# A metaformer block and a recurrence on one core: weights in two DMA groups, another order of work at the last tiles, and ten warm rounds instead of eleven

## The chip, the cores and the metric

The kernel runs on one core of a Trainium2 chip. The metric is the device time of one execution in microseconds; of a set of runs the median is taken.

## The reference

The input `x` is (4, 128, 128, 128) float32. Layer one normalises over channels and applies a convolution-like token block twice (once on the transposed image; both give the same value for each token, so it is computed once and doubled); layer two is a recurrence over 64 steps. Cut to what matters:

```python
t  = ln(t)*g0+b0;  y1 = ln(t)*g1+b1
t  = t + (sigmoid(y1)*y1) @ W_out.T
wht = (ln(t)*g2+b2) @ W_whiten.T
k  = square(relu(wht @ W_key.T));  kv = k @ W_value.T
t  = t + sigmoid(wht @ W_recep.T) * kv          # x' = x + 2t
# second layer, on tokens of x'
Wx = ln(x') @ W.T;  Wx = (Wx-mean)*rsqrt(var+eps)*gamma + beta   # mean, var over all tokens
def step(y, wx_t): return sigmoid(wx_t + y @ V.T)                # 64 sequential steps
out = x' + ys
```

## The kernel before

**Phase 1.** The tokens are cut into NT = 128 tiles of N = 512 columns (4 blocks of 128). A software pipeline (`phase1`) runs on all engines at once: in step m each engine does stage 0 for tile m, stage 1 for tile m-1, and so on up to stage 10. The first 15 steps and the last ones are written out, and the middle is a loop of 4 steps a pass. On every engine instructions run in the order in which `step` writes them. The stages of the end of a tile that matter here are:

- VectorE: `rkv` (receptance times value); GpSimd: `xp` = rkv + xt, the tile of x'; TensorE: `turn(p_xp, xp)`, the transposes from which VectorE takes the statistics "e" (`ste`, `mv_b`); TensorE: `p_wx = wf_T.T @ xp`.
- GpSimd raises the variances to -1/2 (`rs_b`, one such pair of instructions for each tile: `veps_b`, then `pow`). VectorE transposes 32x32 blocks of it (`rs_turn`), SyncE stores that to DRAM (`rs_rows`) and loads it back as rows that are broadcast over the partitions (`rs_bc`), and VectorE multiplies `p_wx` by them, which gives `wx`, and takes `bn_stats` of it.
- For the last LATE = 2 tiles the way through DRAM is replaced: the powers are spread as diagonal matrices (`late_diag`, identity times a column) and TensorE multiplies them with a matrix of ones to obtain the row (`late_row`).

Tiles are stored to DRAM as `x_prime` and `w_x`; the last TAIL = 12 steps of w_x are loaded back early into the buffer `tail`. A wait of one instruction holds everything behind it in its engine's queue.

**Between the phases.** `bn_aggr` combines the statistics, GpSimd takes one power, and VectorE makes `bn_scale` and `bn_bias`.

**Phase 2.** The recurrence is run for 1024 columns at once: the 64 steps of a token sequence follow each other, and each chunk of tokens starts from an approximate state. This state comes from WARM = 11 rounds over the last steps of w_x, the first of which takes `sigmoid(wx*scale + bias)` (state zero). A round or a step is, for each of G = 4 groups of 256 columns: TensorE `v_y` (V times the state), VectorE `argument` (plus the scaled w_x), ScalarE sigmoid. In a step in REDO (17 of the 64) w_x isn't loaded back but made again from x' by two matmuls more, after TensorE has spread the row of powers (`spread`) and VectorE has multiplied (`scaled`). GpSimd adds the state to x' for the steps 0 to 61 in turn, two instructions a step, and after each step SyncE issues its store; VectorE adds for step 62, and step 63 is summed on TensorE and copied by ScalarE. At the end VectorE compares the state of the last warm round's chunk with the true one; if they differ a sequential path would run.

The order of the last stores is written out:

```python
for s in list(range(L - 3)) + [L - 2, L - 1, L - 3]:
    if s == L - 1:
        sp.wait_ge(end_act, G + TPS)
    elif s == L - 2:
        sp.wait_ge(added_dve, TPS)
    else:
        sp.wait_ge(added, TPS * (s + 1))
```

## Time and profile before

| | us |
|---|---|
| median of 3 runs | 1530.81 |
| lowest and highest run | 1530.36, 1532.79 |
| profiled execution, its own time | 1528.93 |
| span of the profiled execution | 1527.1 |
| TensorE busy in the span | 1484.6 (97%) |
| VectorE, ScalarE, GpSimd busy | 1348.1, 1341.1, 1134.0 |

The span runs from the first to the last event on the core; the profiled execution's own time is 1.83 us longer. Times in the rows below are microseconds from the start of the span. Busy shares are means over stages with different limits, so each stage has to be read by itself.

### The profile page before, as it was taken

What the parts mean: (1) busy time and instruction counts of PE and PEld (TensorE: products, weight loads), DVE (VectorE), ACT (ScalarE), POOL (GpSimd) and SP (SyncE); (2) the same over time, 40 slices, a digit from 0 to 9 for tenths busy, and PEclk for the clock granted to TensorE, in tenths of its full rate; (3) what the DMA queues carried; (4) which work ended last, traced back from release to release, by engine and by line L of the source; (5) the groups of instructions that cost most, each with busy time, mean ns of one, the idle gap of its engine ahead of it and who ended that gap; (6) DMA issues with size and microseconds to landing.
All of it is one profiled execution on the core that took longest, in us unless ns stands there. A gap on an engine that the chain in (4) does not pass through costs nothing.

```text
span 1527.1 us, 33289 instructions
## 1 busy us (share of the span) xinstructions
PE 1484.6 (97%) x6573; PEld 1023.4 (67%) x6573; DVE 1348.1 (88%) x5715; ACT 1341.1 (88%) x2747; POOL 1134.0 (74%) x1070
## 2 busy tenths in 40 slices
PE   4999999999999999999999999999999999799998
PEld 3666666666666666666666666666666666377775
DVE  6899999999999999999999999999999996696457
ACT  4999999999999999999999999999999996486556
POOL 7777777777777777777777777777777773359987
PEclk6999999999999999999999999999999999899999
DMA  3455555455555545544555555666665554589998
GB/s 105 129 158 166 165 157 153 154 157 165 165 151 157 154 157 165 165 156 152 157 155 165 165 157 171 210 212 214 220 207 163 184 177 146 192 341 418 419 415 353
DMA packets 126949, 296.73 MB, mean 194 GB/s; under 512 B 21620, under 2 KB 21748, under 8 KB 126904
## 3 DMA queue, kind: packets, MB, share of 16 engines
q1 hardware_dynamic: 126184, 295.39, 58.3%
q10 hardware_dynamic: 720, 0.86, 0.2%
q14 instruction: 31, 0.25, 0.1%
q8 instruction: 14, 0.23, 0.1%
HBM read 194.98 MB, written 101.20 MB: 194 GB/s over the span
## 4 chain that ended last, share of the span: by engine, by line
PE 93%; DVE 3%; issue 1%; DMA 1%; POOL 1%; ACT 0%; ACTq 0%; SPq 0%; DVEq 0%; POOLq 0%
PE bank L433 28%; PE bank L412 11%; PE bank L417 10%; PE bank L419 10%; PE bank L418 10%; PE bank L424 7%; PE bank L485 7%; PE bank L517 6%; PE bank L544 2%; PE bank L545 2%; DVE bank L762 1%; PE bank L529 1%; DVE ahead L804 0%; DMA value_T<-in_value 0%; DMA arena<-rs_rows 0%
## 5 line engine op out<-in xcount | busy, mean ns | idle before, releaser
L433 PE MATMUL bank<-arena,value_T 128*128 128x512 f32 x1024 | 481.4, 592 | 0.4 <-DVE arena L725 0.4
L1003 POOL TENSOR_TENSOR arena<-arena,ln_rows 128x512 f32<-128x512 f32 x128 | 165.0, 1289 | 231.3 <-ACT arena L865 231.3
L417 PE MATMUL bank<-y_hi,key_lo 128*128 128x512 f32 x512 | 324.0, 633 | 0.0
L585 DVE BATCH_NORM_STATS2 st<-arena 128x6 f32<-128x128 f32 x1536 | 317.1, 273 | 6.5 <-POOL arena L1006 4.5
L433 PEld LDWEIGHTS bank<-arena,value_T 128*128 128x128 f32 x1024 | 183.9, 190 | 134.0 <-issue 122.6
L412 PE MATMUL bank<-ident,arena 128*128 128x128 f32 x1536 | 233.7, 275 | 9.6 <-ACT arena L872 8.0
L865 ACT ACTIVATE arena<-arena,shift,rs_a 128x128 f32<-128x128 f32 x512 | 209.9, 482 | 14.1 <-DVE shift L654 11.9
L1019 POOL TENSOR_TENSOR rs_b<-veps_b,neg_half 128x8 f32<-128x8 f32 x130 | 214.2, 1648 | 10.3 <-POOL veps_b L1011 0.2
L412 PEld LDWEIGHTS bank<-ident,arena 128*128 128x128 f32 x1536 | 188.5, 143 | 47.3 <-ACT arena L872 14.8
L872 ACT ACTIVATE arena<-arena,shift,rs_a 128x128 f32<-128x128 f32 x512 | 210.1, 483 | 4.4 <-DVE shift L668 4.4
L990 POOL TENSOR_TENSOR rs_a<-veps_a,neg_half 128x8 f32<-128x8 f32 x121 | 198.3, 1639 | 13.8 <-POOL veps_a L986 6.6
L419 PE MATMUL bank<-y_hi,key_hi 128*128 128x512 f32 x512 | 202.0, 395 | 0.0
L418 PE MATMUL bank<-y_lo,key_hi 128*128 128x512 f32 x512 | 201.6, 394 | 0.0
L1006 POOL TENSOR_TENSOR arena<-arena,ln_rows 128x512 f32<-128x512 f32 x128 | 164.9, 1289 | 10.1
L997 POOL TENSOR_TENSOR arena<-arena 128x512 f32<-128x512 f32 x128 | 164.1, 1282 | 6.3 <-PE bank L485 4.1
L585 DVE BATCH_NORM_STATS2 ste<-bank 128x6 f32<-128x128 f32 x512 | 114.1, 285 | 42.5 <-PE bank L412 39.2
L856 ACT ACTIVATE y_hi<-arena 128x512 fp32r<-128x512 f32 x128 | 80.8, 632 | 74.7 <-issue 52.4
L424 PEld LDWEIGHTS bank<-small_T,arena 128*128 128x128 f32 x1024 | 136.2, 194 | 15.0 <-ACT arena L893 4.3
L424 PE MATMUL bank<-small_T,arena 128*128 128x128 f32 x1024 | 138.0, 279 | 2.7 <-ACT arena L893 2.6
L418 PEld LDWEIGHTS bank<-y_lo,key_hi 128*128 128x128 f32 x512 | 98.2, 192 | 60.8 <-issue 60.3
L417 PEld LDWEIGHTS bank<-y_hi,key_lo 128*128 128x128 f32 x512 | 97.7, 191 | 60.9 <-issue 60.4
L485 PE MATMUL bank<-arena,wf_T 128*128 128x512 f32 x254 | 130.6, 596 | 2.3 <-DVE arena L644 2.3
(169 smaller groups left out, 3068.4 us busy)
## 6 DMA issues: line engine op xcount, KB each, us to landing
arena<-rs_rows SPq DMA_DIRECT2D x130, 512.0 KB, 4.9
arena<-in_x_t SPq DMA_DIRECT2D x128, 256.0 KB, 4.8
arena<-in_x_c SPq DMA_DIRECT2D x128, 256.0 KB, 5.2
x_prime<-arena SPq DMA_DIRECT2D x128, 256.0 KB, 2.0
w_x<-arena SPq DMA_DIRECT2D x128, 256.0 KB, 5.0
ahead<-x_prime SPq DMA_DIRECT2D x40, 512.0 KB, 6.3
out<-ahead SPq DMA_DIRECT2D x40, 512.0 KB, 7.3
arena<-x_prime SPq DMA_DIRECT2D x24, 512.0 KB, 8.3
```

The lines of the kernel that those rows point to most:

```text
L412: mm = pe.transpose(bank[:, j * C:(j + 1) * C], tile[:, j * C:(j + 1) * C], ident[:, :])
L417: pe.matmul(bank, lo, m_hi, start=True, stop=False)
L418: pe.matmul(bank, hi, m_lo, start=False, stop=False)
L419: return pe.matmul(bank, hi, m_hi, start=False, stop=True)
L424: mm = pe.matmul(bank[:, j * C:(j + 1) * C], tile[:, j * C:(j + 1) * C], weights, start=True, stop=True)
L433: return pe.matmul(p_kv[:, :], value_T[:, j * C:(j + 1) * C], hid[j], start=(j == 0), stop=(j == HB - 1))
L485: pe.matmul(p_wx[:, :], wf_T[:, :], xp[n6 % 2], start=True, stop=True).then_inc(wx_mm, 1)
L585: s_ = dve.bn_stats(st[k][:, 6 * j:6 * j + 6], tile[:, j * C:(j + 1) * C])
L865: s_ = act.activation(xn[:, j * C:(j + 1) * C], x_tok[n0 % 2][:, j * C:(j + 1) * C], ACT.Identity, bias=shift0[:, j:j + 1], scale=rs_a[n0 ...
L872: s_ = act.activation(u[:, j * C:(j + 1) * C], t0[n1 % 2][:, j * C:(j + 1) * C], ACT.Identity, bias=shift1[:, j:j + 1], scale=rs_a[(n1 + P ...
L990: pool.tensor_tensor(rs_a[n0 % 2][:, :], veps_a[:, :], neg_half[:, :], ALU.pow).then_inc(rs_a_ok, 1)
L1019: pool.tensor_tensor(rs_b[:, 0:2 * BLK], veps_b[:, :], neg_half[:, :], ALU.pow).then_inc(rs_b_ok, 1)
```

## The change

It has these parts.

- **Prologue.** The five weight loads keep their order on ScalarE's queue, but count on two semaphores: `weights_in` for `small_T`, `key_raw` and `whiten`, and `vecs_in` for `vecs` and `value_T`. TensorE's first products wait for the first group alone; VectorE waits for the second before it multiplies by g2. The rounding of the key and receptance products to fp32r (`prepare_halves`, four instructions) moves from VectorE in step 2 to ScalarE at the end of its step 1; VectorE keeps the two rests (`prepare_rests`) and makes them one step later.
- **Last tiles.** The w_x product of tile 126 goes into another bank and waits no more for VectorE's `wx` of tile 125. VectorE's multiplication and statistics of tile 125 move from inside the pipeline to behind it. GpSimd adds `xp` of tile 127 before it takes the powers of the last but one tile. ScalarE makes the first of the two diagonal matrices. `ones` and `center` are no longer buffers of their own: they lie in tiles of `hid`, and GpSimd sets `ones` at the end of the pipeline. The two subtractions `rse_split` on GpSimd move behind the batch statistics. TensorE's transpose of wf_T waits for another semaphore, and a product of V with a column of -1/2 comes behind it.
- **Rounds.** WARM is 10 and the first round starts from states of 1/2: V times 1/2 is put into a bias of its own (`first_bias`), one instruction for `beta_half` and one for `first_bias`. TAIL is 13; REDO starts at step 18 and ends at 50, where it was 19 to 51 (17 steps either way).

```diff
-    WARM, TAIL = 11, 12
+    WARM, TAIL = 10, 13
-    REDO = list(range(SLOTS + 1, L - TAIL, 2))
+    REDO = list(range(SLOTS, L - TAIL, 2))
...
-        late_wx, late_diag, late_row, late_mm = [xn, xg], [u, gate], [p_u, p_t1], [p_wx, p_hb]
+        late_wx, late_diag, late_row, late_mm = [xn, xg], [u, gate], [p_u, p_t1], [p_hc, p_hb]
...
-                    if is_tile(base, n6, NT - 1):
+                    if is_tile(base, n6, NT - 2):
+                        pe.wait_ge(relu_ok[1], NT)
+                        pe.matmul(late_mm[0][:, :], wf_T[:, :], xp[(NT - 2) % 2], start=True, stop=True).then_inc(wx_mm, 1)
+                    elif is_tile(base, n6, NT - 1):
...
-            pe.wait_ge(weights_in, 16 * 5)
+            pe.wait_ge(weights_in, 16 * 3)
...
+            pe.wait_ge(drain_set, 2)
             for k in range(LATE):
-                pe.wait_ge(late_diag_ok, k + 1)
-                pe.matmul(late_row[k][:, :], ones[:, :], late_diag[k], start=True, stop=True).then_inc(late_row_mm, 1)
+                pe.wait_ge((late_first, late_diag_ok)[k], 1)
+                pe.matmul(late_row[k][:, :], ones, late_diag[k], start=True, stop=True).then_inc(late_row_mm, 1)
...
+            pe.matmul(banks[6][:, 0:1], V_T, neg_half[:, 0:1], start=True, stop=True).then_inc(wf_turned, 1)
...
-            def prepare_halves():
-                dve.wait_ge(pe_prep, 2)
...
+            def prepare_rests():
+                dve.wait_ge(halves, 4)
+                dve.tensor_tensor(key_lo[:, :], p_hc[:, :], key_hi[:, :].bitcast(f32), ALU.subtract).then_inc(halves, 1)
+                dve.tensor_tensor(rec_lo[:, :], p_wx[:, 0:C], rec_hi[:, :].bitcast(f32), ALU.subtract).then_inc(halves, 1)
...
+            def prepare_halves():
+                act.wait_ge(pe_prep, 2)
+                act.activation(hid_bias[:, :], p_kv[:, 0:HB + 1], ACT.Copy).then_inc(halves, 1)
+                act.activation(tanh_half[:, :], p_kv[:, HB:HB + 1], ACT.Copy, scale=0.5).then_inc(halves, 1)
+                act.activation(key_hi[:, :], p_hc[:, :], ACT.Copy).then_inc(halves, 1)
+                act.activation(rec_hi[:, :], p_wx[:, 0:C], ACT.Copy).then_inc(halves, 1)
...
+            dve.wait_ge(wf_turned, 2)
+            dve.tensor_tensor(beta_half[:, :], beta, banks[6][:, 0:1], ALU.subtract).then_inc(bn_dve, 1)
...
+            act.wait_ge(rs_b_ok, NT + PAIR_B - LATE + 1)
+            for j in range(BLK):
+                d = act.activation(late_diag[0][:, j * C:(j + 1) * C], ident[:, :], ACT.Copy, scale=late_rs(0)[:, j:j + 1])
+            d.then_inc(late_first, 1)
```

How the order moves at the last tiles is shown on two engines. On VectorE, from the last `rs_turn` (tile 129 of the powers, which holds the "e" power of tile 125) to the first statistics of tile 127 and on to the batch's, it stood so before:

```order
L725 SCALAR_TENSOR_TENSOR arena<-arena,bank5 128x512 [waits xp_ok,kv_mm]
L644 TENSOR_TENSOR arena<-bank7,arena 128x512 [waits wx_stored1,bn_ok,rows_in1,wx_mm]
L647 BN_STATS bn_parts<-arena 128x6 [waits wx_ok]
L585 BN_STATS ste<-bank6 128x6 [waits aggre_ok,xp_tr]
L585 BN_STATS ste<-bank6 128x6 x3
L591 BN_AGGR mv_b<-ste 128x2 [waits statse_ok,var_b]
L591 BN_AGGR mv_b<-ste 128x2 x3
L647 BN_STATS bn_parts<-arena 128x6 [waits wx_ok]
L735 TENSOR_SCALAR arena<-ident,rs_b 128x128 [waits rs_b_ok]
L735 TENSOR_SCALAR arena<-ident,rs_b 128x128 x3
L735 TENSOR_SCALAR arena<-ident,rs_b 128x128 [waits rs_b_ok]
L735 TENSOR_SCALAR arena<-ident,rs_b 128x128 x3
```

The same place of VectorE after the change:

```order
L727 SCALAR_TENSOR_TENSOR arena<-arena,bank5 128x512 [waits xp_ok,kv_mm]
L649 BN_STATS bn_parts<-arena 128x6 [waits wx_ok]
L592 BN_STATS ste<-bank6 128x6 [waits aggre_ok,xp_tr]
L592 BN_STATS ste<-bank6 128x6 x3
L598 BN_AGGR mv_b<-ste 128x2 [waits statse_ok,var_b]
L598 BN_AGGR mv_b<-ste 128x2 x3
L738 TENSOR_TENSOR arena<-bank7,arena 128x512 [waits wx_stored1,rows_in1,wx_mm]
L740 BN_STATS bn_parts<-arena 128x6 [waits wx_ok]
L743 TENSOR_SCALAR arena<-ident,rs_b 128x128 [waits rs_b_ok]
L743 TENSOR_SCALAR arena<-ident,rs_b 128x128 x3
L750 TENSOR_TENSOR arena<-arena,bank0 128x512 [waits wx_stored0,late_row_mm,late_wx_ok]
L752 BN_STATS bn_parts<-arena 128x6 [waits wx_ok]
```

The product and the statistics of tile 125 (bank7) stood ahead of the statistics "e" of tile 127 (`ste`); now they stand behind them, and one set of four diagonal blocks (TENSOR_SCALAR from `ident`) is gone from this engine.

On GpSimd, from `xp` of tile 126 to the batch's power, the order before was:

```order
L997 TENSOR_TENSOR arena<-arena 128x512 [waits wx_mm,xp_stored0,xp_tr,xt_ok,rkv_ok]
L1011 TENSOR_TENSOR veps_b<-mv_b,eps_b 128x8 [waits rs_b_ok,aggre_ok,aggr2_ok]
L1016 TENSOR_TENSOR rs_b<-veps_b,neg_half 128x4 [waits turned,var_b]
L997 TENSOR_TENSOR arena<-arena 128x512 [waits wx_mm,xp_stored1,xp_tr,xt_ok,rkv_ok]
L1011 TENSOR_TENSOR veps_b<-mv_b,eps_b 128x8 [waits rs_b_ok,aggre_ok,aggr2_ok]
L1016 TENSOR_TENSOR rs_b<-veps_b,neg_half 128x4 [waits turned,var_b]
L1031 TENSOR_TENSOR y2_hi<-ln0_rows,y2_hi 17x512 [waits rse_cut,rs_b_ok]
L1031 TENSOR_TENSOR y2_lo<-ln0_rows,y2_lo 17x512 [waits rse_split,rse_cut]
L1035 TENSOR_TENSOR bn_small<-bn_small,neg_half 128x1 [waits bn_dve,rse_split]
```

And after the change:

```order
L1036 TENSOR_TENSOR arena<-arena 128x512 [waits wx_mm,xp_stored0,xp_tr,xt_ok,rkv_ok]
L1036 TENSOR_TENSOR arena<-arena 128x512 [waits wx_mm,xp_stored1,xp_tr,xt_ok,rkv_ok]
L997 TENSOR_TENSOR veps_b<-mv_b,eps_b 128x8 [waits rs_b_ok,aggre_ok,aggr2_ok]
L1002 TENSOR_TENSOR rs_b<-veps_b,neg_half 128x4 [waits turned,var_b]
L997 TENSOR_TENSOR veps_b<-mv_b,eps_b 128x8 [waits rs_b_ok,aggre_ok,aggr2_ok]
L1002 TENSOR_TENSOR rs_b<-veps_b,neg_half 128x4 [waits turned,var_b]
L1054 MEMSET arena 128x128 [waits kv_mm]
L1063 TENSOR_TENSOR bn_small<-bn_small,neg_half 128x1 [waits bn_dve]
```

The two sums of x' (tiles 126 and 127) now stand together ahead of both powers, the setting of `ones` (MEMSET arena) is new, and the two subtractions on 17 rows have gone behind what is shown.

## Rows read from the trace of the kernel before

**Rows 1.** The page, part 4: shares of the chain by engine.

```profile
PE 93%; DVE 3%; issue 1%; DMA 1%; POOL 1%; ACT 0%; ACTq 0%; SPq 0%; DVEq 0%; POOLq 0%
```

**Rows 2.** Windows: length, engines' busy us, granted TensorE clock, DMA share, GB/s.

```profile
50.00:1260.00 1210.00, 1210.00 (x5474) 828.85 (x5475) 1139.43 (x5093) 1138.65 (x2312) 917.15 (x857) 1.00 0.54 168
1319.00:1322.00 3.00, 2.59 (x3) 1.17 (x4) 2.81 (x13) 0.51 (x1) 0.57 (x2) 0.50 0.78 304
1326.00:1331.14 5.14, 1.97 (x3) 0.41 (x2) 3.30 (x9) 0.28 (x2) 0.55 (x1) 0.50 0.76 241
1331.14:1336.00 4.86, 4.12 (x10) 3.30 (x11) 1.79 (x4) 3.50 (x7) 0.40 (x1) 0.50 0.93 328
1388.00:1492.40 104.40, 104.13 (x443) 79.98 (x443) 51.55 (x137) 61.61 (x138) 94.10 (x76) 1.00 1.03 417
```

**Rows 3.** DMA issues of the first 20 us: size, us to landing.

```profile
arena<-in_whiten ACTq DMA_DIRECT2D x1, 64.0 KB, 5.4
```

**Rows 4.** Timeline, the prologue: start, duration, engine, line, operation, idle before.

```profile
1.68 0.45 ACTq L840 DMA_DIRECT2D arena<-in_whiten  x1
...
8.06 0.80 PE L495 MATMUL bank<-small_T,center 128*128 128x128 f32 x2 [8.06 <-DMA value_T<-in_value]
...
16.20 0.68 DVE L621 CAST key_hi<-bank 128x512 fp32r<-128x512 f32 x1
...
18.89 0.78 ACT L893 ACTIVATE arena<-bank,vecs 128x512 f32<-128x512 f32 x1 [1.21 <-PE bank L412]
...
20.96 1.65 ACT L865 ACTIVATE arena<-arena,shift,rs_a 128x128 f32<-128x128 f32 x4 [1.30 <-DVE shift L654]
```

**Rows 5.** Timeline, the last tiles up to the first warm round.

```profile
1313.95 0.69 DVE L725 SCALAR_TENSOR_TENSOR arena<-arena,bank 128x512 f32<-128x512 f32 x1 [0.26 <-PE bank L433]
...
1315.09 1.26 POOL L997 TENSOR_TENSOR arena<-arena 128x512 f32<-128x512 f32 x1
...
1316.41 0.66 PE L412 MATMUL bank<-ident,arena 128*128 128x128 f32 x4 [1.64 <-POOL arena L997]
...
1318.57 0.69 DVE L644 TENSOR_TENSOR arena<-bank,arena 128x512 f32<-128x512 f32 x1 [3.93 <-DMA arena<-rs_rows]
...
1319.78 0.87 DVE L585 BATCH_NORM_STATS2 ste<-bank 128x6 f32<-128x128 f32 x4
...
1321.63 1.02 POOL L1016 TENSOR_TENSOR rs_b<-veps_b,neg_half 128x4 f32<-128x4 f32 x1
...
1321.71 3.95 DVE L735 TENSOR_SCALAR arena<-ident,rs_b 128x128 f32<-128x128 f32 x8
...
1325.72 2.04 PE L511 MATMUL bank<-arena,ones 128*128 128x512 f32 x2 [1.90 <-DVE arena L735]
...
1327.86 0.69 DVE L742 TENSOR_TENSOR arena<-arena,bank 128x512 f32<-128x512 f32 x1 [0.87 <-PE bank L511]
```

**Rows 6.** Line 735, the diagonal blocks: duration ns min/median/max.

```profile
L735 DVE TENSOR_SCALAR arena<-ident,rs_b x8: 269/278/1382, 1321.7 to 1325.4; 128x128 f32<-128x128 f32 x8
```

**Rows 7.** Timeline, sigmoids of the batch's first use and of two warm rounds.

```profile
1331.14 2.07 ACT L914 ACTIVATE zero_warm<-tail,bn_bias,bn_scale 128x256 f32<-128x256 f32 x4 [2.85 <-DVE bn_bias L757]
...
1338.81 1.70 ACT L919 ACTIVATE zero_warm<-bank,bn_bias 128x256 f32<-128x256 f32 x4 [0.15 <-DVE bank L762]
...
1340.67 1.70 ACT L919 ACTIVATE zero_warm<-bank,bn_bias 128x256 f32<-128x256 f32 x4 [0.15 <-DVE bank L762]
```

**Rows 8.** Timeline, GpSimd's sums in phase 2, VectorE's last steps, the last stores.

```profile
1434.03 5.14 POOL L1046 TENSOR_TENSOR arena<-arena 128x512 f32<-128x512 f32 x4 [0.61 <-ACT arena L919]
...
1492.43 21.47 DVE L762 SCALAR_TENSOR_TENSOR bank<-tail,bn_scale,bank 128x256 f32<-128x256 f32 x48 [3.60 <-PE bank L517]
...
1498.89 19.69 POOL L1046 TENSOR_TENSOR ahead<-ahead,tail 128x512 f32<-128x512 f32 x16
...
1519.76 2.11 SPq L378 DMA_DIRECT2D out<-ahead  x3
```

**Rows 9.** Line 804, VectorE's sum of step 62: duration ns min/median/max.

```profile
L804 DVE TENSOR_TENSOR ahead<-ahead,tail x2: 676/3001/5326, 1513.8 to 1519.1; 128x512 f32<-128x512 f32 x2
```

More of the change, by code:

```diff
@@ L104, in metaformer_kernel @@
         key_raw, key_wT, key_g = hid[3], hid[1], hid[2]
+        ones = hid[1][:, 0:C]
+        center = hid[0][:, C:2 * C]
         whiten, rec_wT, rec_g = xt[3][:, 0:C], hid[0][:, 0:C], xt[2][:, 0:C]
@@ L121, in metaformer_kernel @@
         bn_bias = sb("bn_bias", 1)
+        beta_half, first_bias = sb("beta_half", 1), sb("first_bias", 1)
         table_first = sb("table_first", 1)
@@ L655, in step @@
                                              op0=ALU.mult, op1=ALU.mult).then_inc(shift0_ok, 1)
+                if first(base, n3):
+                    prepare_rests()
                 if live(base, n3):
@@ L914, in _ @@
                 act.activation(warm_y[g], group(wx_step(L - WARM), g), ACT.Sigmoid,
-                               bias=bn_bias[:, 0:1], scale=bn_scale[:, 0:1]).then_inc(y_ok[g], 1)
+                               bias=first_bias[:, 0:1], scale=bn_scale[:, 0:1]).then_inc(y_ok[g], 1)
+            act.wait_ge(bn_ready, 2)
             def state(g, dst, count):
@@ L957, in _ @@
             pool.memset(neg_half[:, :], -0.5).then_inc(pool_prep, 1)
-            pool.memset(ones[:, :], 1.0).then_inc(pool_prep, 1)
             pool.memset(eps_a[:, 0:BLK], EPS0).then_inc(pool_prep, 1)
@@ L966, in _, with powers_b @@
                 pool.memset(zero_warm[:, g * (1 + CH):g * (1 + CH) + 1], 0.0).then_inc(pool_prep, 1)
+            def powers_b(base, n):
+                wait(pool, aggr_ok["2"], upto(base, n + 1))
+                wait(pool, aggr_ok["e"], base + n - PAIR_B + 1)
+                wait(pool, rs_b_ok, base + n)
+                pool.tensor_tensor(veps_b[:, :], variances(mv_b), eps_b[:, :], ALU.add).then_inc(var_b, 1)
+                wait(pool, var_b, base + n + 1)
+                if isinstance(base, int) and base + n >= NT + PAIR_B - LATE:
+                    k = base + n - NT - PAIR_B + LATE
+                    wait(pool, turned, NT + PAIR_B - LATE)
+                    pool.tensor_tensor(late_rs(k), veps_b[:, BLK:2 * BLK], neg_half[:, 0:BLK], ALU.pow).then_inc(rs_b_ok, 1)
+                else:
+                    wait(pool, turned, base + n)
+                    pool.tensor_tensor(rs_b[:, 0:2 * BLK], veps_b[:, :], neg_half[:, :], ALU.pow).then_inc(rs_b_ok, 1)
             def step(base, m):
@@ L1028, in _ @@
+            pool.wait_ge(wf_scaled, 1)
             for t in range(TPS):
```

113 lines of the change are left out of this document (54 added, 59 removed).

## The prediction, made before the changed kernel ran

> **What bounds the kernel now.** I read the chain that ended last first, because it says which engine to follow: 93% of it is TensorE [rows 1]. Then the windows, since such a share is a mean over stages. From 50 to 1260 us TensorE is busy for all 1210.00 us at the full granted clock while VectorE and ScalarE have slack [rows 2]: this stage, nearly 80% of the time, is bound by matmuls, and the change touches none of them. So only its edges and phase 2 are left. In the edges I read the timeline, where the reader should look for the bracket that says how long an engine sat idle and for whom.
>
> Three places stand out. At the start TensorE's first product waits until 8.06 us for a weight that it doesn't use, value_T [rows 4]. At the last tiles VectorE sits idle 3.93 us for the rows that come back from DRAM, until 1318.57, and behind this one instruction stand the statistics of tile 127, GpSimd's last power (1321.63), eight diagonal blocks (3.95 us), a product of ones (1325.72) and the last multiplication (1327.86) [rows 5]; the first warm round starts at 1331.14 [rows 7]. In phase 2 TensorE is busy 104.13 of 104.40 us between 1388 and 1492.4 while the DMA engines are at 1.03 of their share [rows 2], and the end hangs on three last stores, issued from 1519.76 [rows 8].
>
> **The prologue.** The load of whiten, the last of the first group, is issued at 1.68 and lands 5.4 us later, at 7.08 [rows 3, 4]. TensorE starts its products at 7.12 instead of 8.06, 0.94 us earlier, and what VectorE does with them follows. The rounding to fp32r leaves VectorE (key_hi alone takes 0.68 us there [rows 4]) and its next statistics move up; they then wait for GpSimd, whose own chain has moved by the same 0.94. On ScalarE four instructions are added behind the first gate, which ended at 19.67 and will end at 18.73. Their cost there isn't in the trace; from below it is the 0.68 us of key_hi, from above about 1.65, which four 128x128 activations take [rows 4]. I take 1.3, so ScalarE is free at 20.03, where the next normalisation started at 20.96 [rows 4]. So of 0.94 us about 0.9 comes through here. The rests on VectorE come right behind (20.05 to 21.0) and stand ahead of t1 of tile 0, whose product would be ready at 20.9: 0.1 us more is lost. I take a gain of 0.75 us; its bounds are 0 (if a later wait of the fill that doesn't move takes over) and 0.94.
>
> **The last tiles.** I lay the new order along the old clock, without the shift from the prologue.
>
> - rkv of tile 127 ends at 1314.64. GpSimd's xp started at 1315.09 behind a power; now it starts at 1314.70 and ends at 1315.96 (it takes 1.26) [rows 5]. TensorE's transposes (0.66) end at 1316.66, and VectorE isn't stuck now: the statistics start at 1316.7 instead of 1319.78, and the last power follows them by 1.85 us as before (1319.78 to 1321.63), at 1318.55 [rows 5]. GpSimd has done the power before it (1.02) by 1317.3. So the last power ends at 1319.57, 3.1 us earlier. The setting of ones follows; I estimate 0.2 for it, a small part of the 1.26 of an instruction on four times the columns.
> - The rows from DRAM are what stays: nothing ahead of them moves, they land for 1318.57. VectorE's product (0.69) and statistics of tile 125 then end at 1319.87, nearly together with the power, so this wait is now beside the other chain, not ahead of it.
> - ScalarE makes the first diagonal (4 blocks, 1.65 us by the nearest row [rows 4]) from 1317.35 to 1319.0, beside the wait, then copies both late products. These are ready early, as they wait for no VectorE result: two products right behind the transposes.
> - VectorE makes four blocks instead of eight. A block takes 0.27 us, but the longest took 1.38 [rows 6], while a GpSimd subtraction ran beside it. These subtractions are now elsewhere: 1.0 us, until 1320.9, for 3.95.
> - The first row product starts at 1319.8 when ones is set, the second when the diagonal is there. Each takes 2.04 at the half clock (0.50 was granted from 1319 to 1322 [rows 2]; 2.04 is the row at 1325.72 [rows 5]) and about half, 1.1, at the full one. Which it will be depends on how busy the engine was before; it now has two more products before 1319. At the full clock the second multiplication starts at 1322.35, as VectorE does the first one and its statistics from 1320.95 (0.69 each). At the half clock the second row follows the first back to back and ends some 1.7 us behind it, and the multiplication starts at 1323.55.
> - It started at 1327.86, and 3.28 us after it the first sigmoid started [rows 5, 7]. beta_half lies under GpSimd's power, and first_bias takes the place of bn_bias. So the gain is 5.5 or 4.3 us. I take 4.8.
>
> The product of V and the transpose of wf_T come behind the second row and are over, at half clock too, 1 us before VectorE asks for beta_half. The moved subtractions run beside warm rounds, whose VectorE instructions read one operand from PSUM; the cost if that cover fails is two instructions of GpSimd, at most 1.26 us each by its 128x512 row [rows 5], and GpSimd's first sum comes only ten rounds later.
>
> **The rounds.** A warm round takes 1.86 us (1338.81 to 1340.67 [rows 7]); one is gone. One fast step moves from the front to the back, where it takes 21.47/12 = 1.79 [rows 8]: another 0.07. The price comes at the end. GpSimd needs 19.69/8 = 2.46 us for the two sums of a step. It catches up with the states at 1434.03 [rows 8], and falls behind by 2.46 - 1.79 = 0.67 us in each fast step of the tail. There were 10 of them for GpSimd (52 to 61), now there are 11. VectorE's sum of step 62 takes 0.68 us by itself, but the first half took 5.33 [rows 9]: it started at 1513.80 and ended only when GpSimd had ended at 1518.58. So the store of step 62, issued at 1519.76, waits for GpSimd's last sum, and this one ends 0.67 us later against the states. The store of step 63 waits for ScalarE instead, so from 0 to 0.67 of it reaches the end. I take 0.5: the rounds give 1.93 - 0.5 = 1.4 us. The Trainium skill (SBUF — State Buffer, "SBUF: two separate sides") says that VectorE and GpSimd share a pair of ports under an exclusive lock, also for a VectorE instruction with two SBUF inputs against a GpSimd one that reads SBUF, and that the loser blocks fully. By that rule all of the 0.67 would come through and the rounds would give 1.26. The trace agrees, with the 5.33 us against 0.68.
>
> Phase 2 loads one w_x fewer (0.5 MB), which was moved into the stage at 0.54 DMA share [rows 2]. There it is hidden, as TensorE leaves no gap; without that cover it would be 1.25 us at 417 GB/s.
>
> **Sum.** 0.75 + 4.8 + 1.4 = 6.95 us. The profiled execution took 1528.93, which makes 1522.0. It lies 1.9 us below the median of the runs, 1530.81; from that the sum gives 1523.9. I give 1523.8.
>
> **Rivals.**
>
> - *Half the gain at the last tiles.* A wait that I place beside the chain ends last after all: the rows from DRAM, TensorE at the half clock for late products and rows alike, or the setting of ones. For it: four events end between 1319.0 and 1319.9 in my working, and each was read from another order. Against it: VectorE's stall ends at 1318.57 whatever happens, and four blocks less are certain. The drain then gives 2.5, in all 4.65: 1526.2.
> - *The clock takes the round back.* The granted clock was 0.50 from 1331.14 to 1336, with TensorE busy only 1.97 of the 5.14 us ahead of it [rows 2], and this idle gap stays. A round at the half clock costs nearly twice 1.86. If the half clock lasts a round longer here, and another 1.5 us is lost so in the fill, the two cost 3.1: 1526.9. The trace has no row against it, but it can also turn out the other way.
> - *The end by GpSimd.* As above with the port rule and no slack at the stores: 1524.1, within the range.
> - *Slower.* Two buffers of the pool are gone and tail is larger, so every later buffer has another address. If the loop of phase 1 took 0.06 us more for each of its 120 tiles it would cost 7 us and cancel everything; above that the kernel is slower. Nothing in the rows speaks for it: the instructions and their shapes are the same and TensorE has no waits there. 1532 or more.
> - *No effect.* The prologue's gain is lost in the fill and the drain gives only the rivals' 2.5 with the clock against it: 1529.
>
> **Chances.** Forecast 0.66 (1521.3 to 1525.2), half drain 0.16, clock 0.10, no effect 0.05, slower 0.03. A measurement of this kernel can tell about 0.2%, 3.06 us, from no change, so faster means under 1527.75. The first two cases and nearly all of the third lie there: faster 0.91, same 0.06, slower 0.03. The range goes from the best bounds (0.94 + 5.5 + 1.93 = 8.4 below the median, 1522.4, and a microsecond below for the spread of the runs) to the clock case: 1521.3 to 1527.2.
>
> **What would show it.** Right: TensorE's first product at about 7.1; the first gate, at 18.89 before, 0.9 us earlier, and the middle stage 0.75 us earlier; GpSimd's last late power 3 us earlier against the row load's landing; the first warm sigmoid at about 1325.6 in the span, 5.5 us earlier in all; first sum of GpSimd 1.9 us nearer to it; the last store later by up to 0.7 against the last state. Wrong: idle time of TensorE in the middle stage; late row products that start long after 1320; VectorE waiting for loads in phase 2; a half clock in warm rounds longer than 5 us.

## The result, and the profile after

| | before | after |
|---|---|---|
| median of the runs on one chip, us | 1531.80 (1530.36 to 1533.05, 4 runs) | 1517.80 (1517.27 to 1518.35, 4 runs) |
| ratio, 95% interval | | 0.9910 (0.9898 to 0.9922) |
| profiled execution, us | 1528.93 | 1518.35 |
| its span, us | 1527.1 | 1516.5 |

The gain is 14.0 us where 7 to 8 were forecast, and 1517.8 lies below the range. The two profiled executions are only 10.6 us apart. So two things are to be found: what the forecast left out of these 10.6, and what a single pair of traces doesn't show.

The chain that ended last reads as before, TensorE 93% [rows 1]:

```profile
PE 93%; DVE 3%; DMA 1%; POOL 1%; issue 1%; ACT 1%; ACTq 0%; SPq 0%; DVEq 0%; POOLq 0%
```

The windows of after (length, busy us of the five engines, granted clock, DMA share, GB/s), to be laid beside [rows 2]:

```profile
50.00:1250.00 1200.00, 1200.00 (x5426) 821.53 (x5425) 1130.69 (x5054) 1129.20 (x2293) 908.70 (x850) 1.00 0.54 169
1260.00:1270.00 10.00, 9.08 (x44) 6.46 (x43) 5.84 (x30) 7.72 (x17) 6.01 (x6) 1.00 0.44 152
1310.00:1313.00 3.00, 1.42 (x6) 0.49 (x5) 1.34 (x3) 0.28 (x1) 1.53 (x3) 1.00 0.41 111
1322.46:1327.30 4.84, 4.09 (x10) 3.32 (x11) 1.80 (x5) 3.50 (x7) 2.92 (x3) 0.50 0.77 280
```

The middle is full as before, and the first warm round runs at the half clock as before. New is the second row, which the prediction had no eye for. The same ten microseconds in the trace of before:

```profile
1260.00:1270.00 10.00, 6.89 (x23) 4.50 (x22) 5.36 (x27) 5.78 (x13) 4.17 (x4) 0.83 0.49 159
```

My window of before ended at 1260. Just behind it TensorE stood idle for 3.11 us. VectorE had taken the last branch of its loop over tiles, of 28 passes, at 1246.0, and was in the second of the steps that are written out behind the loop; I call this place the exit of the loop. The branch in the trace of before (count; ns min/median/max; first and last start), and the timeline:

```profile
L180 DVEq COMPARE_BRANCH  x28: 55/61/90, 171.1 to 1246.0; - x28
```

```profile
1258.98 0.69 DVE L660 TENSOR_TENSOR arena<-bank,arena 128x512 f32<-128x512 f32 x1
1262.68 1.42 DVE L664 TENSOR_TENSOR y_lo<-arena,y_hi 128x512 fp32r<-128x512 f32 x1 [3.01 <-issue]
...
1264.20 0.64 PE L417 MATMUL bank<-y_hi,rec_lo 128*128 128x512 f32 x1 [3.11 <-issue]
1264.64 0.63 PE L418 MATMUL bank<-y_lo,rec_hi 128*128 128x512 f32 x1
```

and of after:

```profile
1259.14 0.68 DVE L668 TENSOR_TENSOR y_lo<-arena,y_hi 128x512 fp32r<-128x512 f32 x1
...
1264.26 0.68 DVE L592 BATCH_NORM_STATS2 st<-arena 128x6 f32<-128x128 f32 x3 [4.16 <-issue]
...
1269.36 0.63 PE L413 MATMUL bank<-ident,arena 128*128 128x128 f32 x4 [0.92 <-issue]
1272.12 0.47 PE L418 MATMUL bank<-y_hi,rec_lo 128*128 128x512 f32 x1 [0.42 <-issue]
```

"issue" means that the engine waited for nothing the profile shows. VectorE stands still once in both kernels, even longer after (4.16 us against 3.01). But before it stands ahead of y_lo, which the very next product of TensorE needs; after, y_lo is done and it stands within statistics that have slack. So TensorE loses 0.92 + 0.42 us instead of 3.11, and it stays at the full clock (a 128x512 product takes 0.39 to 0.40 there), where before its products took 0.63 for the next 3 us. The first gate of a tile shows the sum: its interval, 9.95 us in the middle, was 14.50 at this place and is 11.81.

The start. whiten, the last load of the first group, landed 5.8 us after its issue:

```profile
7.52 0.80 PE L499 MATMUL bank<-small_T,arena 128*128 128x128 f32 x2 [7.52 <-DMA arena<-in_whiten]
...
18.27 0.78 ACT L912 ACTIVATE arena<-bank,vecs 128x512 f32<-128x512 f32 x1 [1.21 <-PE bank L413]
18.95 0.17 ACT L856 ACTIVATE hid_bias<-bank 128x5 f32<-128x5 f32 x1
19.00 0.17 ACT L857 ACTIVATE tanh_half<-bank 128x1 f32<-128x1 f32 x1
19.06 0.61 ACT L858 ACTIVATE key_hi<-bank 128x512 fp32r<-128x512 f32 x1
19.53 0.30 ACT L859 ACTIVATE rec_hi<-bank 128x128 fp32r<-128x128 f32 x1
20.16 1.65 ACT L884 ACTIVATE arena<-arena,shift,rs_a 128x128 f32<-128x128 f32 x4 [0.33 <-DVE shift L656]
```

Against [rows 4] the first product is 0.54 us earlier and the next normalisation 0.80. The four roundings take 0.88 us together (18.95 to 19.83), where I had taken 1.3.

The last tiles, beside [rows 5]:

```profile
1311.39 1.26 POOL L1036 TENSOR_TENSOR arena<-arena 128x512 f32<-128x512 f32 x1 [3.95 <-PE bank L489]
...
1315.27 1.01 POOL L1002 TENSOR_TENSOR rs_b<-veps_b,neg_half 128x4 f32<-128x4 f32 x1
1316.23 0.20 POOL L1054 MEMSET arena<- 128x128 f32 x1
...
1315.47 0.69 DVE L738 TENSOR_TENSOR arena<-bank,arena 128x512 f32<-128x512 f32 x1 [0.61 <-PE bank L486]
...
1316.80 0.86 DVE L743 TENSOR_SCALAR arena<-ident,rs_b 128x128 f32<-128x128 f32 x4
...
1316.73 2.10 PE L516 MATMUL bank<-arena 128*128 128x512 f32 x4 [1.66 <-POOL arena L1054]
```

VectorE's multiplication by the rows from DRAM waited 0.61 us instead of 3.93, since its statistics of tile 127 were done in the meantime. (The bracket names a product of TensorE's that this multiplication doesn't need; the load of the rows landed at 1315.39, 0.08 us ahead of it.) Four diagonal blocks take 0.86 instead of eight in 3.95. Both rows of ones (4 matmuls) take 2.10 us: the full clock. The first warm sigmoid:

```profile
1322.46 2.07 ACT L939 ACTIVATE zero_warm<-tail,first_bias,bn_scale 128x256 f32<-128x256 f32 x4 [3.20 <-DVE first_bias L767]
```

It was at 1331.14 [rows 7]: 8.68 us earlier, where I had expected 5.5. Of these, 5.04 fall between the statistics of tile 125 (1304.07 before, 1300.43 after) and the sigmoid, 0.70 in the start, and the rest at the exit of the loop.

The end, VectorE's sum of step 62 [rows 9] and its last cast:

```profile
1503.84 6.46 DVE L815 TENSOR_TENSOR ahead<-ahead,tail 128x512 f32<-128x512 f32 x2
...
1513.66 0.14 DVE L824 CAST agree_i<-agree_f 1x1 int32<-1x1 f32 x1
```

This pair of sums took 6.46 us instead of 5.93, 0.53 more: GpSimd is further behind, as forecast. But from the cast to the end of the span it is 2.84 us, and in before 4.11. That is 1.27 us which no term of mine held. (The spans are printed to 0.1 us, so these two are good to 0.05.)

### The profile page after: what moved, and what is told of

It reads as the page before. It is cut to its first block, busy times and chain, and to the rows that moved or that the text cites. A ratio compares the mean times of both kernels' runs of the same rounds, so it can differ in the third digit from the quotient of the medians.

```text
span 1516.5 us, 33269 instructions
## 1 busy us (share of the span) xinstructions
PE 1479.7 (98%) x6567; PEld 1020.9 (67%) x6567; DVE 1343.0 (89%) x5705; ACT 1341.0 (88%) x2751; POOL 1133.8 (75%) x1070
## 4 chain that ended last, share of the span: by engine, by line
PE 93%; DVE 3%; DMA 1%; POOL 1%; issue 1%; ACT 1%; ACTq 0%; SPq 0%; DVEq 0%; POOLq 0%
PE bank L434 29%; PE bank L413 11%; PE bank L418 10%; PE bank L420 10%; PE bank L419 10%; PE bank L425 7%; PE bank L489 7%; PE bank L524 6%; PE bank L551 2%; PE bank L552 2%; DVE bank L773 1%; PE bank L536 1%; DVE ahead L815 0%; DMA arena<-in_whiten 0%; ACT arena L884 0%
## 5 line engine op out<-in xcount | busy, mean ns | idle before, releaser
L592 DVE BATCH_NORM_STATS2 st<-arena 128x6 f32<-128x128 f32 x1536 | 317.1, 273 | 12.2 <-POOL arena L1047 5.9
L884 ACT ACTIVATE arena<-arena,shift,rs_a 128x128 f32<-128x128 f32 x512 | 209.9, 483 | 12.2 <-DVE shift L656 9.9
```

Source lines behind the costliest of these rows:

```text
L592: s_ = dve.bn_stats(st[k][:, 6 * j:6 * j + 6], tile[:, j * C:(j + 1) * C])
L884: s_ = act.activation(xn[:, j * C:(j + 1) * C], x_tok[n0 % 2][:, j * C:(j + 1) * C], ACT.Identity, bias=shift0[:, j:j + 1], scale=rs_a[n0 ...
```

## The experiments

All were timed against the kernel before on the same chip. Since the exit of the loop was in no row of mine, the first four ask for it and for the spread of before.

**The kernel before, unchanged.**

> The kernel before once more, unchanged, for the part of the gain that the two profiled executions don't show: its profiled execution took 1528.93 us, but the four others 1530.36 to 1533.05. Theory A: it spreads by some 3 us from one execution to another, and the profiled one was its best; then the spans of the other executions lie 1.5 to 4 us above 1527.1, at a lower mean granted clock than 0.984, because the stretch of half clock at the exit of the loop over tiles (3 us in the trace of before) is longer in them. Rival B: the whole spread is around the span (start and end), and all spans lie within 0.5 us of 1527.1.

1531.26 us (1528.18 to 1533.64, 12 runs). Both theories fall. The spans reach from 1526.4 to 1531.8, so the spread is real, but the mean granted clocks (0.986 to 0.993) aren't below the 0.984 of the first trace, and the exit of the loop is the same here (a gate's interval of 14.51 us). In this profiled execution the time went in the start:

```profile
13.28 1.87 PE L500 MATMUL bank<-vecs,arena 128*128 128x1 f32 x8 [2.16 <-DVE wf_T L615]
...
15.43 2.06 PE L502 MATMUL bank<-arena,center 128*128 128x512 f32 x2
...
17.95 0.17 DVE L619 COPY hid_bias<-bank 128x5 f32<-128x5 f32 x1 [1.85 <-PE bank L503]
```

In the trace that I read before predicting, the same rows are:

```profile
13.15 1.05 PE L500 MATMUL bank<-vecs,arena 128*128 128x1 f32 x8 [2.16 <-DVE wf_T L615]
...
16.06 0.17 DVE L619 COPY hid_bias<-bank 128x5 f32<-128x5 f32 x1
```

The eight products took 1.87 us instead of 1.05, nearly twice as long, and the roundings on VectorE waited 1.85 us for them. All five kernels profiled with the roundings still on VectorE, apart from that first trace, show this wait (1.85 to 1.9 us). The change takes the roundings out of VectorE's path: after it the fourth gate comes at 42.57 us where these products take 1.05 us, and at 42.73 where they take 1.86, as in its repeat. That the one trace I had read was without this wait was chance. Such a start isn't rare, though: of the 21 executions of before beside the last experiments, nine took 1528.4 to 1529.0 us at a mean granted clock of 0.984 or 0.985, as the first trace did (1528.93 at 0.984), and twelve took 1529.4 to 1530.8 at 0.987 to 0.993. That the nine have the short start is an inference; they left no trace.

**The changed kernel with the old count of instructions.**

```diff
             dve.tensor_scalar(center[:, :], ident[:, :], -1.0 / C, None, ALU.add).then_inc(dve_prep, 1)
+            for _ in range(9):
+                dve.wait_ge(pool_prep, 13)
             phase1(dve, step)
```

> The changed kernel, with nine waits that are already fulfilled added to VectorE's program ahead of everything; they build into five more instructions, so that as many stand ahead of its loop over tiles as in the kernel before (732, where the changed kernel has 727). Theory A: VectorE's stall at the exit of the loop comes at a place fixed by the count of instructions ahead of it, so it comes back to just ahead of y_lo, TensorE waits some 3 us there and runs at half clock after it, and the time rises by 2.7 us, to 1520.5. Rival B: the shorter exit of the changed kernel has another cause (its other order of work, or chance), and the time stays at 1517.8 within 0.3.

1522.34 us (1519.90 to 1523.76, 6 runs), ratio 0.9945 (0.9931 to 0.9958); the changed kernel beside the next runs has 0.9917. The profile shows the stall back ahead of y_lo, the gate's interval back at 14.49, TensorE busy 6.89 of the ten microseconds from 1260. Theory A is shown by the trace: five instructions that do nothing cost 2.5 us at a place 1250 us later. In time the two ratios are 4.3 us apart, but their intervals allow 2.5 as well.

**The first part alone.**

```diff
-            for dst, src in ((small_T[:, :], small_d), (key_raw, key_d), (whiten, whiten_d), (vecs[:, :], vecs_d),
-                             (value_T[:, :], value_d)):
+            for dst, src in ((small_T[:, :], small_d), (key_raw, key_d), (whiten, whiten_d)):
...
+                if first(base, n1):
+                    prepare_halves()
```

> The kernel before with the first part of the change alone: the weights in two groups, the rounding of the key and receptance weights on ScalarE, the remainders later on VectorE. VectorE has 727 instructions ahead of its loop, as in the changed kernel. Theory A (the count places the stall): 0.7 us from the start and 2.9 at the exit of the loop, 3.6 in all, a profiled span near 1523.5. Rival B (the part is worth what its own stretch shows): 0.7 to 1.0 us, a span near 1526.3, with TensorE idle about 3 us at the exit of the loop as before.

1525.26 us (1523.98 to 1526.98, 6 runs), ratio 0.9965 (0.9953 to 0.9978): 5.3 us below before (3.4 to 7.2). Theory A gave 3.6, which the interval doesn't exclude. By the stages of the traces, below, it is 2.4 in the start, where the roundings' wait of the first experiment is gone, and 2.5 at the exit. A part for which I had written 0.75 us is worth about 5.

**All but the first part.** On the changed kernel:

```diff
-                if first(base, n1):
-                    prepare_halves()
...
+                if first(base, n2):
+                    prepare_halves()
```

The second pair of lines is VectorE's, and the weights are in one group again.

> The changed kernel without the first part: the weights in one group and all roundings on VectorE as before, the order of the last tiles and the ten rounds as changed. VectorE has 732 instructions ahead of its loop. Theory A: the stall stays ahead of y_lo; the last tiles give 5.0 us and the rounds with the end 1.9, so a profiled span near 1520.1 and some 3.6 us above the changed kernel. Rival B (the order of the last tiles is what shortened the exit of the loop): a span near 1517.2, 0.7 to 1.0 above the changed kernel.

1524.59 us (1521.81 to 1525.34, 6 runs), ratio 0.9955 (0.9941 to 0.9968). The exit of the loop is as long as before (14.36), so rival B falls. The profiled execution fell on the other side of a bound of mine:

```profile
1323.03 3.75 PE L516 MATMUL bank<-arena 128*128 128x512 f32 x4 [0.72 <-POOL arena L1049]
```

Here both rows of ones ran at the half clock, 3.75 us instead of 2.10, and the stretch to the first warm sigmoid is 2.5 us longer than in the others that have this order. The clock isn't all of it. GpSimd's last `xp` came later as well:

```profile
1317.68 1.26 POOL L1031 TENSOR_TENSOR arena<-arena 128x512 f32<-128x512 f32 x1 [5.02 <-DMA x_prime<-arena]
```

It waited for a store of x_prime and started 2.15 us behind the start of VectorE's last `rkv`, in the eight others with this order 1.08. The span, 1523.5, is 7.0 us above that of the changed kernel where theory A gave 3.6: 2.4 in the start, 2.4 at the exit and 2.9 at the last tiles, less 0.6 behind them.

**The changed kernel, unchanged, on another chip.**

> The changed kernel once more, unchanged, on the same chip as the kernels beside it, since the restored count (1522.34 us) was timed on another chip than the 1517.8. Theory A (the instruction count is worth 2.7 us at the exit of the loop and nothing else): about 1519.6 here. Rival B (the rest of the 4.5 us is the padding's own cost at another place): 1517.8 within 0.5.

1518.85 us (1517.12 to 1519.02, 5 runs) against 1531.04 for before, ratio 0.9917 (0.9903 to 0.9930). Neither number of the expectation can be told from it alone; the stages of the two profiled executions differ by 2.3 us at the exit and by 0.4 or less elsewhere.

**The kernel before with 18 instructions more, and the changed one with 23 more.** At the same place, nothing else (35 waits in the kernel before, 45 in the changed one):

```diff
+            for _ in range(35):
+                dve.wait_ge(pool_prep, 13)
             phase1(dve, step)
```

> The kernel before with 18 more instructions (fulfilled waits) ahead of VectorE's loop, in a stretch where VectorE waits 2.0 us for the first tile anyway; nothing else is changed. The stall at the exit of the loop came at VectorE's 1025th instruction or the next in both kernels; with 18 more, that place lies within the loop, the next multiple of 128 lies over 100 instructions behind the loop. Theory A (the stall is the fetch of the next piece of the program, which is asked for only when the loop is left): no stall over 1 us at the exit, the gate's interval there 10 to 11 us instead of 14.5, and a time 3.5 to 4.5 us below before, 1526.5, without any edit of the change. Rival B (leaving a loop costs this stall wherever the boundary is): it moves by 18 instructions and the time stays within 1.5 us of before.

> The changed kernel with 23 more instructions ahead of VectorE's loop, so that its loop ends where that of the padded kernel before ends (750 instructions ahead of it). Theory A: the gate's interval of 11.8 us at the exit of the loop falls to 10 to 11, and the time falls 1.0 to 1.9 us below that of the changed kernel. Rival B: the stall only moves to another place of the order, and the time is the changed kernel's or up to 2.7 us above it.

Before with 18 more: 1527.07 us (1525.82 to 1528.53, 11 runs), ratio 0.9974 (0.9965 to 0.9983), 4.0 us below before (2.6 to 5.4), for 18 instructions that compute nothing. The gate's intervals at the exit are 12.14 and 9.35 instead of 14.50 and 9.97. But the stall isn't gone, as theory A would have it:

```profile
1259.28 0.25 DVE L591 BATCH_NORM_AGGREGATE mv_a<-st 128x2 f32<-128x6 f32 x2 [2.23 <-issue]
1259.45 0.65 DVE L725 SCALAR_TENSOR_TENSOR arena<-arena,bank 128x512 f32<-128x512 f32 x1
```

It is 2.23 us long and now stands in the middle of four aggregations, in the first step behind the loop, whose last branch is at 1247.4. So the time lies in the range of theory A, but not by its mechanism. The changed kernel with 23 more: 1518.25 us (1518.11 to 1518.92, 5 runs), the same ratio 0.9917 as the changed kernel: the two can't be told apart. Its padding cost 0.7 us at the first gate (18.95 instead of 18.27), which the start gave back by the fourth, and its stall of 2.09 us costs about as much as the one it replaced.

**The changed kernel without the rounds part.**

```diff
-    WARM, TAIL = 10, 13
+    WARM, TAIL = 11, 12
...
-                               bias=first_bias[:, 0:1], scale=bn_scale[:, 0:1]).then_inc(y_ok[g], 1)
+                               bias=bn_bias[:, 0:1], scale=bn_scale[:, 0:1]).then_inc(y_ok[g], 1)
```

> The changed kernel with the third part undone: eleven rounds from the states of before, 12 w_x kept, no halved bias ahead of the first sigmoid. VectorE's count ahead of the loop stays 727. Theory A: the part is worth 1.4 us as forecast, 0.7 of it between the first warm sigmoid and the last cast and the rest in the last 4 us, so the time is 1.4 to 2 us above the changed kernel. Rival B: the 1.27 us that the stretch behind the last cast lost (4.11 to 2.84 us) belongs to the order of the last tiles; then that stretch stays near 2.9 us here, and the time is only 0.7 us above the changed kernel.

1520.66 us (1519.53 to 1521.18, 5 runs): 1.8 us above the changed kernel of the same chip, with ratios whose intervals overlap, 0.9930 (0.9917 to 0.9944) beside 0.9917 (0.9903 to 0.9930). The last stretch is back at 4.10, so it belongs to this part.

**One more instruction on SyncE.**

```diff
+            sp.wait_ge(out_done[0], 16)
+            sp.wait_ge(out_done[0], 16)
             for s in out_done:
                 sp.wait_ge(s, 16 * (L // 4))
```

> The changed kernel with two fulfilled waits more in SyncE's program, behind its last store, which build into one more instruction, so that its program is as long as before (789 instead of 788). In the five profiled kernels with 789 the stretch from VectorE's last cast to the end is 4.10 to 4.18 us, in the five with 788 it is 2.84 to 3.04 us. Theory A: this length decides it (a piece of SyncE's program that is fetched or not at the end); the stretch returns to 4.1 us and the time rises by 1.1 us above the changed kernel (1518.85 beside its last runs). Rival B: the rounds' shorter programs of the other engines (TensorE's is 3 instructions shorter, VectorE's 2) or the order of the last stores decide it, and the stretch stays at 2.9 us.

The profile settles it: from the cast (1512.76) to the end (1516.9) it is 4.14 us again, with ten rounds and all else as changed. SyncE's program is one load of w_x shorter after the change, and in this trace the one instruction brings back the 1.2 us at the end. The times don't show it: 1518.78 us (1518.23 to 1519.23, 5 runs) is no more than the 1518.85 that the changed kernel took on this chip, and the ratio, 0.9933 (0.9919 to 0.9947), overlaps with 0.9917.

**The two groups alone.** The first part without the roundings' move, and one instruction more, so that the count stays 732.

```diff
-            pe.wait_ge(weights_in, 16 * 5)
+            pe.wait_ge(weights_in, 16 * 3)
```

> The kernel before with the weights in two groups alone; the roundings stay on VectorE at their place and its count ahead of the loop stays 732. Theory A: 0.5 to 0.8 us as forecast, and the further gain that the first part showed in time (5.25 us, of which 0.7 in the start and 2.7 at the exit of the loop are accounted for) comes from the roundings, which wait for TensorE's products at half clock in most executions (17.95 us instead of 16.06) and no longer stand in the path of the changed kernel; a time 0.7 us below before, the interval from the first gate to the fourth still 24.4 or 25.8 us. Rival B: the two groups alone bring 2 us or more.

1529.46 us (1527.63 to 1530.83, 11 runs), ratio 0.9999 (0.9990 to 1.0008), so between 1.2 us lost and 1.5 gained. The first gate is at 18.07 us and the fourth at 44.33, where the others with VectorE's roundings have 44.61 to 45.25. The groups are worth some 0.6 us; rival B is out.

**The last tiles alone.**

```diff
-                if live(base, n9, -LATE):
+                if live(base, n9, -LATE - 1):
...
+            act.wait_ge(rs_b_ok, NT + PAIR_B - LATE + 1)
+            for j in range(BLK):
+                d = act.activation(late_diag[0][:, j * C:(j + 1) * C], ident[:, :], ACT.Copy, scale=late_rs(0)[:, j:j + 1])
```

> The kernel before with the second part alone: the order of the last tiles' sum, statistics and products with the identity, the ones set late; weights, roundings and rounds as before, VectorE's count 732 and SyncE's program 789 instructions. Theory A: 4.8 us as forecast (5.0 by the profiled executions), the exit of the loop 14.5 us and the last stretch 4.1 us as before; a time 4.5 to 5.5 us below before. Rival B: the part is worth less on its own, 2.6 us (its half drain case), and the rest of it came from the other parts.

1525.36 us (1524.46 to 1526.63, 11 runs), ratio 0.9975 (0.9966 to 0.9984): 3.8 us (2.4 to 5.2). The profiled stretch from the last gate to the first warm sigmoid is 46.44 us, 5 less than before. In this trace 1.0 us of it is lost again between the first warm sigmoid and the last cast (192.86 against 191.85), which leaves 4.1, close to the timed 3.8. Rival B's 2.6 is at the edge of the interval, and the trace speaks against it.

**The changed kernel with 80 more.** The same loop with range(160).

> The changed kernel with 80 more instructions ahead of VectorE's loop (807), so that its 1025th instruction lies deep in the loop and the next multiple of 128 some 65 behind its end. The stall was 3.0 us with 732 in front, 4.2 with 727, 2.2 with 750, each time at about the 1025th instruction. Theory A: it comes there again, in the loop's last trip; TensorE's cost is what VectorE's slack at that place leaves, 1 to 4.6 us, so the time is within 1 below and 2.7 above the changed kernel, plus up to 1 us for the padding, which no longer fits VectorE's wait of 2.0 us at the start. Rival B: the stall belongs to the stretch behind the loop; then there is none here and the time falls 1.5 to 1.9 us below the changed kernel's.

1523.55 us (1522.85 to 1525.40, 5 runs), 0.9965 (0.9952 to 0.9979). The padding cost far more than I gave it: VectorE's first statistics waited 8.08 us, and the first gate came at 23.69 instead of 18.27. The stall is there again:

```profile
L181 DVEq COMPARE_BRANCH  x28: 55/61/90, 175.9 to 1250.7; - x28
...
1251.24 0.20 DVE L634 STREAM_TRANSPOSE rs_turn<-rs_b 128x32 f32<-128x32 f32 x1
1253.82 0.69 DVE L640 TENSOR_TENSOR arena<-bank,arena 128x512 f32<-128x512 f32 x1 [2.38 <-issue]
```

It stands right behind the loop's last branch, and not in its last pass as theory A had it. Rival B had the stretch right, but not the time: there is a stall here too. Counted through VectorE's records, the 277 of the loop once, the first behind the stall is the 1,087th in all fourteen profiled executions, whatever stands there: 78 behind the loop's last branch with 732 ahead of the loop, 83 with 727, 60 with 750 and 3 with 807. The expectations, which speak of the 1025th, took it some 60 instructions, one step of the pipeline, too early. So none of the experiments brought the place into the loop, and what would happen there isn't shown.

In each of the fourteen stalls one packet of the instruction queue q14 begins, the only one since at least 75 us before: in before at 1259.95, in after at 1262.53, with 80 more at 1251.93.

**The stages of the profiled executions, in us.** "Gate" is the start of ScalarE's `gate` of a tile (the first is at 18.89 us in before); the last column goes to the end of the span and is good to 0.05 us, every other difference is one of two starts in one trace.

| kernel | VectorE's count | 4th gate at | 4th to last gate | to first warm sigmoid | to last cast | to end |
|---|---|---|---|---|---|---|
| before | 732 | 43.27 | 1236.33 | 51.54 | 191.85 | 4.11 |
| before again | 732 | 45.25 | 1236.35 | 52.52 | 191.60 | 4.18 |
| two groups alone | 732 | 44.33 | 1236.31 | 51.06 | 192.00 | 4.10 |
| first part alone | 727 | 42.44 | 1233.61 | 50.91 | 192.38 | 4.16 |
| before, 18 more | 750 | 44.74 | 1233.33 | 50.96 | 191.67 | 4.10 |
| last tiles alone | 732 | 44.61 | 1236.29 | 46.44 | 192.86 | 4.20 |
| all but first part | 732 | 44.96 | 1236.24 | 48.89 | 190.46 | 2.95 |
| without rounds part | 727 | 42.23 | 1233.63 | 46.33 | 192.21 | 4.10 |
| after | 727 | 42.57 | 1233.87 | 46.02 | 191.20 | 2.84 |
| after again | 727 | 42.73 | 1234.03 | 45.99 | 191.31 | 3.04 |
| after, one more on SyncE | 727 | 42.04 | 1233.75 | 46.01 | 190.96 | 4.14 |
| after, old count | 732 | 42.56 | 1236.31 | 46.41 | 191.68 | 2.94 |
| after, 23 more | 750 | 42.68 | 1233.74 | 46.41 | 190.49 | 2.98 |
| after, 80 more | 807 | 48.04 | 1232.90 | 46.46 | 191.63 | 2.87 |

## Why the prediction was wrong

The forecast was faster, and it is, but by twice as much. The last column is the difference between the means of the kernels that have a part and those that don't (the start without the first trace of before and the kernels with the groups alone or 80 more, the exit by the counts 732 and 727, the last tiles without the half clock case):

| stage | forecast | one pair of traces | groups of the table |
|---|---|---|---|
| start | 0.75 | 0.70 | 2.4 |
| exit of the loop | 0 | 2.46 | 2.5 |
| last tiles | 4.8 | 5.52 | 5.1 |
| to the last cast | 1.4 for both | 0.65 | 1.0 |
| to the end | | 1.27 | 1.2 |
| sum | 6.95 | 10.60 | 12.2 |

The stages cut the pair's 10.6 at the last gate, which is why its fourth row differs a little from the 5.04 above. The 12.2 of the last column lies in the intervals of both ratios of the changed kernel: 11.9 to 15.6 us by the first, 10.7 to 14.9 by the second. Its 2.4 for the start holds for executions of before with the roundings' wait; with the short start it is 0.7.

**The middle stage: this step failed.** "This stage, nearly 80% of the time, is bound by matmuls, and the change touches none of them. So only its edges and phase 2 are left." It was a term put at nothing, and the runs show 2.5 us there. The first sentence is true up to 1260 us, where my window ended. The exit of the loop lay between this window and the next, at 1319, with TensorE idle 3.11 us and then 3 us at the half clock. The change touched no instruction there. VectorE has five instructions fewer ahead of its loop, the stall stays at the same number of its program, and so five instructions of the order slip past it, `y_lo` among them. The experiments with the old count, with 18, 23 and 80 more move the work against the stall by the count alone. That the stall is a wait for instructions is an inference, if a close one: a packet of the instruction queue lies in every one of them, but the traces don't say for which engine. The Trainium skill (Runtime: NRT & Kernel Launch, "Instruction fetch mechanics") says that an engine's instructions are refilled in blocks of 256, and that the cost of crossing from one block into the next is mostly hidden. The 1,087th instruction is no multiple of 256, so the trace doesn't confirm the blocks. If the stall is such a refill, its 2.1 to 4.2 us weren't hidden, and the measurement decides.

**The start: the size held for one execution only.** 0.75 was forecast and the pair of traces gives 0.70, by a first product 0.54 us earlier (I had 0.94, as whiten took 5.8 us to land instead of 5.4) and roundings of 0.88 us instead of 1.3. But I took a single trace for the kernel. In the five others the roundings wait 1.85 to 1.9 us for slow products, and moving them to ScalarE removes this. It is the term that was mis-sized: 2.4 us in such an execution. So the 1.9 us by which the profiled execution lay below the median were no constant to be added to both kernels; most of them were what the change takes away.

**The last tiles: right at the full clock.** The order of events was as I laid it out: xp ahead of both powers, the last power 2.7 us earlier against the statistics of tile 125 (14.84 us behind them instead of 17.56; I had 3.1), the wait for the rows from DRAM beside the chain, ones set in 0.20 us as estimated. The bounds of 4.3 and 5.5 stood for the clock of the row products, and both cases occurred: 1.96 to 2.77 us for the rows in eight profiled kernels and 3.75 in one. At the full clock the gain was 5.5 in the pair and 5.1 on average, where I had 5.5. In the half clock case the stretch was 48.89 us, 2.5 us less than before where I had 4.3; there a store, which I did not have, also put the last `xp` of GpSimd 1.07 us later. The 4.8 that I took is met by neither case.

**The rounds: the sum is near, the parts aren't.** One round of 1.86 was to go, less 0.5 for GpSimd. VectorE's last sum took 0.53 us more, as forecast. From the first warm sigmoid to the end of VectorE's last step it is 182.33 us in before (1331.14 to 1513.47) and 181.05 in after (1322.46 to 1503.51), 1.28 less instead of 1.93. Half a microsecond of the rest is the clock rival, at a sixth of its size: in before the fourth set of sigmoids started 7.67 us behind the first [rows 7], which makes 11.39 us for the sixth at 1.86 us each, and in after the sixth starts 11.89 us behind the first, with the clock still at 0.87 in this window:

```profile
1327.30:1332.20 4.90, 4.90 (x21) 3.64 (x20) 4.08 (x10) 3.89 (x9) 0.00 (x0) 0.87 0.92 312
```

```profile
1334.35 1.70 ACT L945 ACTIVATE zero_warm<-bank,bn_bias 128x256 f32<-128x256 f32 x4 [0.15 <-DVE bank L773]
```

The experiment without this part measures 1.8 us in all, and 1.2 of it comes from one instruction less on SyncE and not from a round.

**The rivals.** Half the gain at the last tiles needed a wait that took over, and only the half clock did, with a store beside it, in one execution. The clock rival cost 0.5 us of its 3.1. The slower one (0.06 us per tile by other addresses) doesn't appear: a tile takes 9.95 to 9.96 us in all traces. The loop has 28 passes of four steps, 112 and not 120. The range failed since every case shared the missing term; the rivals varied the edges that I had listed.

**What stays open.** What fixes the stall at the 1,087th instruction, why it lasts 2.1 us in one kernel and 4.2 in another, and what it does inside the loop; why SyncE's one instruction makes 1.2 us; and what makes the first products slow in some executions.

## What to carry to other kernels

Lay the windows over the whole span without a gap, above all over the places where a loop is entered or left: what a change costs there isn't seen in the instructions that it edits, since here five instructions more or less ahead of a loop put a stall of microseconds in the way of the critical engine or took it out. Find the loop's end by the engine's own last branch, and not by the work of another engine: in before and after VectorE was a step and more past its loop when it stalled. When a tuned kernel with a loop gains or loses a few microseconds that no edit explains, compare the "issue" waits at the loop's exit and at the end of the program, and restore the old count with waits that are already fulfilled to tell the two apart. Read a second profiled execution of the kernel before if its runs spread wider than the effect: a wait that is there in many executions may be missing in the one that you read.

## What the runs showed of the hardware

- VectorE stood still once for 2.1 to 4.2 us ahead of the same number of its program, the 1,087th instruction, in all fourteen profiled executions, 3 to 83 instructions behind its loop, and a packet of the instruction queue q14 begins in each of these stalls. With 3.0 us ahead of an instruction that TensorE waits for, the cost was 4.6 us over two tiles; with 4.2 us five instructions later it was 1.9.
- Fulfilled waits aren't always free: in the changed kernel 23 more instructions of them cost 0.7 us at the first gate and 80 more 5.4 (18.27, 18.95 and 23.69 us); in the kernel before 18 more cost nothing there that shows (18.95 beside 18.89 and 19.01).
- The granted clock doesn't tell the whole speed in the first 20 us: from 13 to 15 us its row says 1.00 in both traces of before, and yet the same eight small products took 1.05 us in one and 1.87 in the other.
- A rounding copy from PSUM of 128x512 takes 0.61 us on ScalarE and 0.68 on VectorE.
